# A recommendation tower rebuilt: eight tables by lookup, gram blocks by quadrant, pair packing inside VectorE, and a new order on TensorE

### Which function is being tuned?

```python
B, F, D = 2048, 26, 128
e = jnp.stack([tbl_f[ids[:, f]] for f in range(26)], axis=1)      # tables of 1000 to 125000 rows, fp32
combined = jnp.concatenate([dense[:, None, :], e], axis=1)        # 2048 x 27 x 128
interactions = jnp.einsum('bfd,bgd->bfg', combined, combined)
pairs = interactions[:, iu0, iu1]                                 # upper triangle, 351 values
h = jnp.concatenate([dense, pairs, dense], axis=1)                # 607
h = relu(h @ W_top1 + b_top1)                                     # 512
h = relu(h @ W_top2 + b_top2)                                     # 256
y = h @ W_top3                                                    # 1
```

### What was edited?

Eight tables (2, 3, 8, 9, 22 to 25) are looked up, 18 gathered. All eight are staged at once. ScalarE copies looked-up rows straight to xT, which now has one buffer for each parity of the tile, features in a new order with the hot ones last. The gram of four samples is 128x108; each engine copies whole 27-column diagonal quadrants, one per 32 partitions, for eight groups at a time. VectorE then transposes 32x32 blocks, so that samples lie on partitions, and copies 26 pieces of 14 columns (364 rows of weights, unused ones zero, in an order laid by the host); TensorE transposes that back into z. The packing DMAs are gone. The weights are loaded on the sync queue behind the tables. TensorE takes two gram chunks, two lookups and two layer quarters at a time. The loops are written out.

```diff
@@ layout
-MAX_HOT = 7
+HOT = (2, 3, 8, 9, 22, 23, 24, 25)
+STEP = FEATS + 1
+PER_STEP = 14
+PAIR_ROWS = (FEATS - 1) * PER_STEP
+    COLD_RUNS = [list(range(r, min(r + 4, NC + 1))) for r in range(0, NC + 1, 4)]
+    def fills(u):
+        out = [("hot", u, 0), ("hot", u, 1), ("cold", 2 * u, 0), ("hot", u, 2), ("cold", 2 * u, 1)]
+        if u:
+            out.append(("z", 2 * u - 1, 0))
+        out += [("cold", 2 * u, 2), ("hot", u, 3), ("cold", 2 * u, 3), ("cold", 2 * u, 4)]
+        out += [("cold", 2 * u + 1, r) for r in range(3)] + [("z", 2 * u, 0)]
+        return out + [("cold", 2 * u + 1, 3), ("cold", 2 * u + 1, 4)]
...
@@ sync queue
-                for run in PACK:
-                    pack_run(sp, run, parity, z_pack).then_inc(z_packed, 16)
             for h, f in enumerate(HOT):
-                if h >= STAGES:
-                    sp.wait_ge(table_cut, h - STAGES + 1)
+                sp.dma_start(stage[:, h, :], tables[f].rearrange("(p k) d -> p (k d)", k=HOT_ROWS)
+                             ).then_inc(table_landed[h], 16)
...
@@ TensorE
+            def begin(fill):
+                n = NUMBER[fill]
+                if n >= 2:
+                    if FILLS[n - 2][0] == "z":
+                        pe.wait_ge(z_cut, emptied_dve(n - 2))
+                    else:
+                        pe.wait_ge(emptied, n - 1)
+                return t_ps[n % 2]
+            def gram(t, c):
+                n = CHUNKS * t + c
+                if c == 0:
+                    pe.wait_ge(emptied, NUMBER["cold", t, RUNS - 1] + 1)
...
+                if n >= 2:
+                    pe.wait_ge(out_act, n - 1)
+                    pe.wait_ge(out_dve, n - 1)
+                for i in range(GROUPS):
+                    s0 = GROUP * (GROUPS * c + i)
+                    four = xT[t % 2][:, s0:s0 + GROUP, :]
+                    last = pe.matmul(g_ps[c % 2][:, i, 0:WIDE], four.rearrange("d s f -> d (s f)"),
+                                     four[:, :, 0:FEATS], start=True, stop=True)
+            def turn_z(t):
+                bank = begin(("z", t, 0))
+                pe.wait_ge(z_packed, t + 1)
+                for q in range(PQ):
+                    last = pe.transpose(bank[:, q, :], zc[:, P * q:P * (q + 1)], ident[:])
+            for u in range(UNITS):
+                even, odd = 2 * u, 2 * u + 1
+                for h in (0, 2):
+                    if u:
+                        gram(even - 1, h)
+                        gram(even - 1, h + 1)
+                    look_up(u, h)
+                    look_up(u, h + 1)
+                turn(even, 0)
+                look_up(u, 4)
+                look_up(u, 5)
+                turn(even, 1)
+                if u:
+                    turn_z(even - 1)
+                turn(even, 2)
+                look_up(u, 6)
+                look_up(u, 7)
+                turn(even, 3)
+                turn(even, 4)
+                if u + 1 < UNITS:
+                    spread_indices(u + 1, 0)
+                for i in (0, 2):
+                    gram(even, i)
+                    gram(even, i + 1)
+                    if u:
+                        layer(u - 1, i)
+                        layer(u - 1, i + 1)
+                    turn(odd, i // 2)
+                if u:
+                    layer(u - 1, 4)
+                turn(odd, 2)
+                if u:
+                    layer(u - 1, 5)
+                turn_z(even)
+                if u:
+                    layer(u - 1, 6)
+                turn(odd, 3)
+                turn(odd, 4)
+            for i in range(CHUNKS):
+                gram(TILES - 1, i)
+            turn_z(TILES - 1)
+            for i in range(LAYERS):
+                layer(UNITS - 1, i)
@@ VectorE
+            def pack(t):
+                dve.wait_ge(out_act, CHUNKS * (t + 1))
+                dve.wait_ge(out_dve, CHUNKS * (t + 1))
+                dve.transpose(zf[:].rearrange("p (f g) -> p g f", g=FEATS), zg[t % 2][:]).then_inc(z_turned, 1)
+                dve.wait_ge(z_turned, t + 1)
...
+                dve.tensor_copy(zc[:, 0:PAIR_ROWS].rearrange("p (g k) -> p g k", k=PER_STEP),
+                                zf[:, 0:STEP * (FEATS - 1)].rearrange("p (g c) -> p g c", c=STEP)[:, :, 1:PER_STEP + 1]
+                                ).then_inc(z_packed, 1)
+                if u:
+                    copy_gram(even - 1, 0)
+                    copy_gram(even - 1, 1)
+                one_hot(u, 3)
...
+                one_hot(u, 4)
+                if u:
+                    copy_gram(even - 1, 3)
+                    pack(even - 1)
...
+                one_hot(u, 5)
+                one_hot(u, 6)
+                if u:
+                    cut_z(even - 1)
+                one_hot(u, 7)
...
@@ ScalarE
+            def copy_hot(u, c):
+                bank = begin(("hot", u, c))
...
+                place = NC + 1 + 2 * c
+                for a in range(2):
+                    last = act.copy(xT[a][:, :, place:place + 2],
+                                    bank[:].rearrange("d (h a) s -> d a s h", a=2)[:, a])
+                last.then_inc(emptied, 1)
...
+                act.copy(xT[t % 2][:, :, places[0]:places[-1] + 1],
+                         bank[:, 0:len(places), :].rearrange("d f s -> d s f")).then_inc(emptied, 1)
```

More of the change, by code:

```diff
@@ L13, with pair_rows, dlrm_tower @@
 P = 128
+HOT = (2, 3, 8, 9, 22, 23, 24, 25)
 HOT_TABLE = 1000
 HOT_ROWS = 8
-MAX_HOT = 7
-def dlrm_tower(nc, dense, ids, tables, w1, b1, w2, b2, w3, y):
+HOT_P = HOT_TABLE // HOT_ROWS
+NF = 26
+FEATS = NF + 1
+COLD = tuple(f for f in range(NF) if f not in HOT)
+ORDER = (0,) + tuple(f + 1 for f in COLD) + tuple(f + 1 for f in HOT)
+STEP = FEATS + 1
+PER_STEP = 14
+PAIR_ROWS = (FEATS - 1) * PER_STEP
+def pair_rows():
+    number, n = {}, 0
+    for a in range(FEATS):
+        for b in range(a + 1, FEATS):
+            number[a, b] = n
+            n += 1
+    out, seen = [], set()
+    for g in range(FEATS - 1):
+        for k in range(1, PER_STEP + 1):
+            i, j = divmod(STEP * g + k, FEATS)
+            a, b = sorted((ORDER[i], ORDER[j]))
+            if a == b or (a, b) in seen:
+                out.append(-1)
+            else:
+                seen.add((a, b))
+                out.append(number[a, b])
+    assert len(seen) == n
+    return out
+def dlrm_tower(nc, dense, ids, hot_ids, tables, w_pairs, w_dense, w_dense2, b1, w2, b2, w3, y):
     B, D = dense.shape
-    NF = len(tables)
-    FEATS = NF + 1
-    PAIRS = FEATS * NF // 2
     H1, H2 = w2.shape
@@ L42, in dlrm_tower @@
     UNIT = 2 * P
+    NH, NC = len(HOT), len(COLD)
     M1, M2 = H1 // P, H2 // P
[L45 to L109, removed]
@@ L113, in dlrm_tower @@
[L113 to L132, removed]
@@ L159, in dlrm_tower @@
+    FILLS = [fill for u in range(UNITS) for fill in fills(u)] + [("z", TILES - 1, 0)]
+    NUMBER = {fill: n for n, fill in enumerate(FILLS)}
     with ExitStack() as ctx:
@@ L170, in dlrm_tower @@
         idx = sb("idx", [P, TILES, NF], I32)
+        hot_idx = sb("hot_idx", [P, B], F16)
+        pick = sb("pick", [P, NH, P], F16)
+        ident = sb("ident", [P, P])
+        row_of = sb("row_of", [HOT_P, HOT_ROWS])
         emb = sb("emb", [P, 2, NC + 1, D])
[L173 to L188, removed]
-            pass
-        z = [sb(f"z{i}", [P, Q, UNIT]) for i in range(2)]
-        z_pack = sb("z_pack", [P, PQ, UNIT])
+        xT = [sb(f"xT{a}", [P, P, ROWS]) for a in range(2)]
+        with nc.sbuf_tensor("stage", [HOT_P, NH, HOT_ROWS * D], F32) as stage:
+            pass
+        hot_low = sb("hot_low", [HOT_P, NH, HOT_ROWS * D], F32R)
+        hot_high = sb("hot_high", [HOT_P, NH, HOT_ROWS * D], F32R)
+        with nc.sbuf_tensor("ones", [P, P], F32) as ones:
+            pass
+        onehot = [sb(f"onehot{i}", [HOT_P, HOT_ROWS, UNIT], F32R) for i in range(ONEHOTS)]
+        zg = [sb(f"zg{a}", [P, FEATS, ROWS]) for a in range(2)]
+        zf = sb("zf", [P, ROWS * FEATS])
+        zc = sb("zc", [P, PQ * P])
         z_high = sb("z_high", [P, K1, UNIT], F32R)
@@ L270, in dlrm_tower @@
         dense_tiles = dense.rearrange("(p t) d -> p t d", t=TILES)
[L274 to L294, removed]
         def weight_chunk(i):
             if i < K1:
-                return wz_high[:, i, :], wz_low[:, i, :], wz[:, i, :]
+                rows = LAST_ROWS if i == PQ - 1 else P
+                return wz_high[0:rows, i, :], wz_low[0:rows, i, :], wz[0:rows, i, :]
@@ L373, in _ @@
+            sp.wait_ge(y_copied, UNITS)
+            y_rows = y.rearrange("(n j t) o -> j n (t o)", j=GROUP, t=TILES)
+            for j in range(GROUP):
+                sp.dma_start(y_rows[j], y_sb[ROWS * j:ROWS * (j + 1), :]).then_inc(y_stored, 16)
+            sp.wait_ge(y_stored, 16 * GROUP)
         @block.gpsimd
@@ L399, in _ @@
-            pool.wait_ge(z_dve, 2 * GRAMS * UNITS)
-            pool.wait_ge(z_act, 2 * GRAMS * UNITS)
-            for run in POOL_PACK:
```

(250 more changed lines are left out.)

581 lines of the change are left out of this document (149 added, 432 removed).

### What does the profiler show before the change?

How to read it: one execution, slowest core, us unless ns; L and a number is a source line. 1 busy time by engine, 2 the same in 40 slices (tenths; PEclk the granted TensorE clock), 3 DMA queues, 4 the chain that set the end, 5 groups by cost and what they waited for, 6 DMA issues and landing times.

```text
span 460.8 us, 8767 instructions
## 1 busy us (share of the span) xinstructions
PE 376.1 (82%) x2952; PEld 361.7 (78%) x2952; DVE 292.5 (63%) x652; ACT 310.5 (67%) x816; POOL 301.8 (65%) x322
## 2 busy tenths in 40 slices
PE   4454779788878996899968995999878997795995
PEld 2453779688868995889968995999878997794984
DVE  6374677688947884479636874579637865434721
ACT  2324527898786778677776778676776769868833
POOL 5787777777777777777777777777777777000130
PEclk9655999999989999799979998899979997987999
DMA  5447222222221222122212222122211222000010
GB/s 135 149 161 219 55 53 60 57 59 75 65 58 52 70 71 65 51 58 72 68 51 53 73 65 63 51 58 71 66 52 51 73 64 62 19 18 2 4 32 1
DMA packets 20422, 29.78 MB, mean 65 GB/s; under 512 B 8602, under 2 KB 14006, under 8 KB 20394
## 3 DMA queue, kind: packets, MB, share of 16 engines
q0 software_dynamic: 10080, 20.08, 17.1%
q1 hardware_dynamic: 8054, 7.60, 5.2%
q10 hardware_dynamic: 2260, 1.77, 1.3%
HBM read 26.54 MB, written 0.01 MB: 58 GB/s over the span
## 4 chain that ended last, share of the span: by engine, by line
ACT 28%; SPq 23%; PE 22%; DMA 10%; issue 8%; DVE 7%; ACTq 1%
SPq L294 23%; ACT z L618 13%; DMA stage<-in_tbl 7%; ACT xT L889 7%; PE g_ps L470 6%; PE t_ps L429 5%; DVE z L618 4%; PE h_ps L478 3%; ACT xT L853 3%; DVE onehot L648 2%; PE h_ps L480 2%; PE h_ps L479 2%; DMA z_pack<-z 2%; ACT h L867 2%; PE t_ps L443 2%
## 5 line engine op out<-in xcount | busy, mean ns | idle before, releaser
L394 POOL DMA_INDIRECT emb<-in_tbl,idx x304 | 295.4, 972 | 95.1 <-issue 90.2
L618 DVE COPY z<-g_ps 27x56 f32<-27x56 f32 (+1 forms) x512 | 125.6, 245 | 44.1 <-PE g_ps L470 37.5
L470 PE MATMUL g_ps<-xT 128*123 128x104 f32 x1024 | 133.5, 279 | 12.7 <-ACT xT L889 5.1
L648 DVE TENSOR_TENSOR onehot<-s_ps,row_of 125x2048 fp32r<-125x2048 f32 x56 | 127.0, 2288 | 21.5 <-PE s_ps L412 20.3
L618 ACT COPY z<-g_ps 27x56 f32<-27x56 f32 (+1 forms) x512 | 126.6, 247 | 16.6 <-PE g_ps L470 10.2
L470 PEld LDWEIGHTS g_ps<-xT 128*123 128x123 f32 x1024 | 126.4, 198 | 14.3 <-ACT xT L889 5.6
L429 PE MATMUL t_ps<-onehot,hot 125*128 125x256 f32 x896 | 126.3, 297 | 11.1 <-DVE onehot L648 9.1
L429 PEld LDWEIGHTS t_ps<-onehot,hot 125*128 125x128 f32 x896 | 116.9, 201 | 12.8 <-issue 9.7
L889 ACT COPY xT<-t_ps 128x512 f32<-128x512 f32 x80 | 82.8, 1070 | 1.3 <-PE t_ps L443 1.0
L443 PE MATMUL t_ps<-ident,emb 128*128 128x128 f32 x320 | 52.6, 292 | 23.5 <-ACT xT L889 15.6
L443 PEld LDWEIGHTS t_ps<-ident,emb 128*128 128x128 f32 x320 | 39.5, 151 | 26.6 <-ACT xT L889 17.8
(11 more groups left out here) (71 smaller groups left out, 285.2 us busy)
## 6 DMA issues: line engine op xcount, KB each, us to landing
emb<-in_tbl,idx POOLq DMA_INDIRECT x304, 2.5
stage<-in_tbl SPq DMA_DIRECT2D x7, 500.0 KB
emb<-in_r_dense_features SPq DMA_DIRECT2D x16, 64.0 KB
w2s<-in_W_top ACTq DMA_DIRECT2D x1, 512.0 KB, 4.1
wz<-in_W_top ACTq DMA_DIRECT2D x1, 512.0 KB
wd<-in_W_top ACTq DMA_DIRECT2D x1, 256.0 KB
wz<-in_W_top ACTq DMA_DIRECT2D x1, 256.0 KB
z_pack<-z SPq DMA_DIRECT2D x14, 8.0 KB
```

The source lines that it names most:

```text
L394: pool.indirect_dma_start(emb[:, slot, slot_of[f + 1], :], None, tables[f][:, :], bass.IndirectOffsetOnAxis(ap=idx[:, 2 * u + slot, f:f + ...
L470: last = pe.matmul(g_ps[i // 2 % 2][0:P - ROWS + FEATS, i % 2, n * WIDE:(n + 1) * WIDE], x[:, s0:s0 + GROUP, :].rearrange("d s f -> d (s f ...
L618: last = copy(zz[ROWS * j:ROWS * j + FEATS, s, :, :, 0:nq], g[ROWS * s:ROWS * s + FEATS, :, :, s, j:j + GROUP * (nq - 1) + 1:GROUP])
L648: dve.tensor_tensor(onehot[h % 2][:], here, rows, ALU.is_equal).then_inc(onehot_ready, 1)
```

### How long did it take before?

| what | value |
|---|---|
| time, median of 3 runs | 466.13 us (463.93 to 466.8) |
| the profiled execution | 462.58 us, span 460.8 us |
| PE busy | 376.1 us (82%), x2952 |
| DVE busy | 292.5 us (63%), x652 |
| ACT busy | 310.5 us (67%), x816 |
| POOL busy | 301.8 us (65%), x322 |
| mean granted TensorE clock | 0.913 |
| chain by engine | ACT 28%, SPq 23%, PE 22%, DMA 10%, issue 8%, DVE 7% |
| L618 copies of gram blocks, DVE and ACT | x512 each, 125.6 and 126.6 us, 245 and 247 ns |
| L394 gathers on POOL | x304, 295.4 us, 972 ns |
| L443 table transposes | x320, 52.6 us, 292 ns |
| L788 conversions of staged tables, starts | 18.45, 22.78, 27.19, 31.58, 36.07 us |

### What was predicted before the run?

The prediction took TensorE to set the pace, its idle time deciding. A first unit ending near 72 us, seven units of 56 and a serial tail of about 33 gave 497 us, range 466 to 526.

### Faster or slower?

Run time went up by 20.2%.

The changed kernel took 558.02 us (median of 10 runs, 556.6 to 561.14) against 464.23 us before (461.58 to 466.8): ratio 1.202, 95% interval 1.199 to 1.206. The profiled execution took 561.02 us, with a span of 559.3 us.

What follows compares the result with a forecast made beforehand.

Steps and rivals of the forecast that it cites:

- What lowered the other engines didn't count: Whole kernel: the removed pack issues, pack wait and copies are mostly not TensorE's work, while the added work is.
- The rival: Units: the vanished pack wait was the real limiter; a unit takes 50 us, end near 455; faster by over 1% 0.17.
- The first unit near 72 us: Start: the first unit, held by eight tables about 4.4 us apart and the weight cut before unit 1, ends near 72.
- A unit of 56 us: Two tiles on TensorE: 51.2 + 3.2 + 5, at most 59 us, more likely 56; seven such units.
- 3.2 of added TensorE work: Per unit: a lookup 2.0 us, six z transposes about 0.7, wider gram columns 0.5, less two table transposes.
- 5 of new idle: TensorE per unit: idle time rises from about 9 us to about 14 because work is dealt out in coarser order.
- the sixth one-hot: VectorE's queue in a unit: packing there delays this one-hot by about 2.4 us.
- the quarters sharing a bank: Layers on TensorE: quarters in pairs share one bank, about 1.1 us of waiting for each pair.
- the gram starts: TensorE in a unit: both tiles' first grams wait for copies of about 1.07 us.
- the z banks: TensorE in a unit: the z banks wait for copies of about 1.07 us.
- the shading: Unit time: lowered from at most 59 us to 56 because copies to contiguous places may shorten.
- A serial tail of 33 us: End of the kernel: after seven units of 56 us, a serial tail of about 33 us.

### Why was the prediction right in direction and wrong in size?

**The main cause.** The changed kernel lost 93.8 us (558.0 against 464.2), and 58.6 of them came back when instructions were only moved, with every operation kept. With TensorE taking one gram chunk, one lookup and one layer quarter at a time instead of two, and the other engines following that order, the kernel took 534.7 us. With one one-hot made ahead of the block transpose and packing copy in VectorE's queue, it took 534.5. With the first unit's table and weight work reordered, 549.6. With all three, 499.4. So the larger part of the loss lies in the order of the instructions: the rebuild removed work from engines that had time, and put what was left in an order in which TensorE waits for what other engines do first.

By the profiled spans 60.4 us came back: 12 in the first unit, 35 as less idle time of TensorE in seven units (a unit is the work on two tiles; idle 10.4 us of it, then 5.4) and 13 as less busy time (51.5 us of a unit, then 49.6). The kernel before idled 6.6 us in a unit, so some 8 of the 35 us are idle time that it had too. The rest of the loss is work added to TensorE and the edges, told under "What is left".

**What lowered the other engines didn't count: right.** The prediction said that the packing DMAs and gram copies removed are mostly not TensorE's. ScalarE's busy time fell by 130 us and the packing runs vanished, and the end moved later. (It took half the gram copies to go; 512 on each engine became 160 on ScalarE and 96 on VectorE, each of them larger.) The rival, that the wait for packing (23% of the chain before) was the real limiter and a unit would take 50 us, fell: a unit took 61.9 us, and 55.0 with the order mended, against 51.3 before. What the packing DMAs cost alone wasn't tried.

**The first unit near 72 us: wrong by 12.5.** The second unit's grams began at 84.5 us. In unit 0 VectorE cut table 5 and table 7 (numbered from 0 in order of landing) ahead of one-hots that needed neither, and ScalarE waited for VectorE to sum the dense weights before it could copy the last transposes, which left TensorE idle for 6.18 us. Moving those took the start to 74.0 us. The table loads had been counted, not the queue behind them.

**A unit of 56 us: the step that failed most.** The sum was 51.2 + 3.2 of added TensorE work + 5 of new idle, at most 59, shaded to 56 because copies to contiguous places may shorten. They did shorten, from 1071 to 589 ns, and the unit still took 61.9 us on average. The waits were listed rightly: the sixth one-hot, the quarters sharing a bank (13.1 us over seven units), the gram starts, the z banks. Idle time was put at 9 us before and 14 after; in the steady units it was 6.6 and 10.4, so it grew by 3.8 where 5 had been counted. The mis-sized term was TensorE's busy time: it rose from 44.7 to 51.5 us a unit, 6.8 where 3.2 had been priced. (The price's own parts, 2.0 + 0.7 + 0.5 less 0.2 for two table transposes, come to 3.0.) With the order mended it is 49.6, still 4.9 more. So of the 5.9 us above 56, 3.6 are busy time that wasn't priced and 3.4 the shading, less 1.2 of idle time that didn't come. Taking 3 us off for a copy that mostly overlaps had no row behind it.

The lookups are the larger part of that busy time. They alone, in five units before and seven after (length, busy of PE and PEld, granted clock, DMA share, GB/s):

```profile
101.50:357.90 256.40, 72.66 (x545) 67.13 (x545) 0.94 0.24 62
```

```profile
84.50:517.70 433.20, 130.80 (x896) 120.39 (x896) 0.95 0.14 38
```

That is 14.5 us a unit for seven lookups and 18.7 for eight: 4.2 more, where 2.0 had been priced. The eighth lookup itself was priced rightly, for leaving out 14 of its 16 matmuls took 1.8 us off each unit (1.4 with the order mended). Part of that is a half-clock stretch that fell among the layers before: no lookup ran at 1.2 GHz then, and 3.4 us of them a unit do after. Over the whole unit the clock explains little. The granted mean was 0.94 before and 0.95 after, so that TensorE spent about 6 us of a unit at 1.2 GHz in both; by the clock's record it was busy for 4.4 us of them before and 5.9 after, which makes some 0.75 of the 6.8 us, an estimate. What else changed is how often TensorE stops: 91 waits in seven units, 13 in each, against 27 in five, 5.4 in each. A group of matmuls behind a wait lasts a little longer than one in a dense stretch (3.82 us against 3.72 for the same 32 gram instructions). That the breaks make up the rest is argued and not shown; no run took it apart.

**A serial tail of 33 us: wrong by 8.6.** From the last odd tile's first gram to the end took 41.6 us. From 540 to 559 us TensorE was granted 0.50, 1.2 GHz, after waiting for packing, the cut of z and each quarter's activation; one layer matmul followed the other every 0.21 us instead of 0.12. The prediction names no clock for the tail. At the full clock the tail would have come to about 31.5 us, an estimate: from 527.1 us on TensorE stayed at half clock and was busy for 20.3 us, and half of that comes off.

**The sum.** 12.5 + 7 x 5.9 + 8.6 = 62 us, the distance between 497 and the profiled span of 559.3.

**What is left.** With the three edits the kernel is still at 1.077 of before. By spans that is 498.9 - 460.8 = 38 us: seven units at 55.0 instead of 51.3 us, 26, and 12 at the edges. The eighth lookup explains about 12 of the 38 (486.9 against 498.9 with most of one lookup out, one execution). The z transposes, the other lookups' added time, the wider gram and the tail have the rest between them; no run took them apart, and no kernel was run with the eight tables and the old packing DMAs.

### What carries over to other kernels?

When a change strips work from engines that have slack and adds some to the one that paces the kernel, price only the pacing engine: its added work, and each place where its next instruction waits for another engine's queue. Here two equal steps in a row on TensorE waited for the buffer that they share; dealing unlike steps out one by one took the waits behind the layer activations (13.1 us) and the gram copies (6.9 us) away with no operation added. Before rewriting more, move what isn't urgent (a pack of 2.4 us) behind what TensorE waits for: one swap in VectorE's order was worth 23.5 us here.

### What did the runs show of the hardware that was not expected?

- VectorE's 32x32 block transpose of 864 fp32 elements per partition took 1941 ns, 2.2 ns an element, while the copy of 364 elements behind it took 350 ns (median of 16), 0.96 ns an element. The Trainium skill, "Vector Engine (DVE) Microarchitecture Reference", section 3.8, says that the transpose sustains one element per cycle per lane; at the 0.96 GHz that "VectorE: DVE Perf Modes" of the Trainium skill gives, that would be an estimated 0.9 us. The trace disagrees for fp32 with this strided output, and the measurement decides.
- A half-clock stretch didn't always go with the wait in front of it. With the 2.76 us wait gone, the next wait, of 1.21 us, was followed by one in the same unit (granted clock 0.64 from 288.3 to 293.0). Over the seven units the time at half clock fell all the same, from 43 us to 30, and to 21 with all three edits; the mean clock over the units rose from 0.95 to 0.96 and 0.97.
- The copy of a transposed bank on ScalarE, 128x512 fp32 to SBUF, took 1071 ns before, with neighbouring words written 128 bytes apart, and 589 ns in the changed kernel, with four neighbouring words written side by side.
- The clock in the tail. These two windows of the changed kernel (length, busy of PE, PEld, DVE, ACT, POOL, then granted clock, DMA share, GB/s) show it:

```profile
520.00:540.00 20.00, 12.94 (x78) 11.81 (x77) 5.18 (x10) 6.22 (x18) 0.00 (x0) 0.68 0.00 1
540.00:559.00 19.00, 12.41 (x53) 11.18 (x51) 0.85 (x2) 2.79 (x7) 0.00 (x0) 0.50 0.01 0
```

TensorE was busy for 65% of both, and the clock was at 0.50 from 527.1 us to the end. The Trainium skill, "TensorE: Matmul & The Clock Gate", part 1, says that the gate has two states, half and full; the trace agrees, with 1.00 from 299.0 to 332.2 us and 0.50 here.
